# Reordering VectorE's and ScalarE's work inside one batch of a linear attention with squared queries and keys

### What is the reference?

```python
q, k, v = split(layernorm(x) @ Wqkv + bqkv)
q = q - q.mean(axis=2); k = k - k.mean(axis=2)
q2 = q * q; q2 = q2 / (q2.sum(axis=2) + 1e-7); q2 = l2norm(q2, axis=-1)     # per token
k2 = k * k; k2 = k2 / (k2.sum(axis=2) + 1e-7); k2 = l2norm(k2, axis=-2)     # per channel, over the tokens
kv = einsum('bnc,bnd->bcd', k2, v)
x = x + (v + einsum('bnc,bcd->bnd', q2, kv) / sqrt(512)) @ Wln + bln
```

### What was edited?

On VectorE, `kv`'s low part (and with it `split_k` and the norm's maximum) goes ahead of `normalise(b + 1)`, which moves behind `take_qk(b, 2)`; `weigh_q(done)` moves from in front of `take_vv(b, 2)` to behind `transpose_x(b + 1)`. On ScalarE, the squares of tile 3 move behind the high parts of `kvl`. No operation is added or left out.

```diff
-            def square(b, u):
+            def square(b, *ts):
-                w.wait_ge(k2_ev, (b - 1, u), b >= 1)
-                for t in (2 * u, 2 * u + 1):
+                w.wait_ge(k2_ev, (b - 1, ts[0] // 2), b >= 1)
+                for t in ts:
...
-                    square(b, 0)
+                    square(b, 0, 1)
...
                     fourth(b, 0)
-                    square(b, 1)
+                    square(b, 2)
                 if done >= 0:
                     w.wait_ge(kn_inv, done)
...                  # the high parts of kvl
                 if b < B:
+                    square(b, 3)
                     transpose_x(b + 1)
...
                     scale_k(b, 0)
-                if 1 <= b < B:
-                    normalise(b + 1)
                 if done >= 0:
                     w.wait_ge(kv_hi, done)
...                  # kv's low part, split_k(b, 0), the norm's maximum
                     take_qk(b, 2)
+                if 1 <= b < B:
+                    normalise(b + 1)
+                if b < B:
                     take_qk(b, 3)
-                if done >= 0:
-                    weigh_q(done)
-                if b < B:
                     take_vv(b, 2)
...                  # the low parts of kvl
                     take_vv(b, 3)
                     transpose_x(b + 1)
+                if done >= 0:
+                    weigh_q(done)
+                if b < B:
                     scale_k(b, 1)
                 if done >= 0:
                     take_y(done, 0)
```

### What did one profiled run look like?

How to read it: one execution, slowest core, us unless ns; L and a number is a source line. 1 busy time by engine, 2 the same in 40 slices (tenths; PEclk the granted TensorE clock), 3 DMA queues, 4 the chain that set the end, 5 groups by cost and what they waited for, 6 DMA issues and landing times.

```text
span 1688.3 us, 35759 instructions
## 1 busy us (share of the span) xinstructions
PE 1596.3 (95%) x12470; PEld 1339.4 (79%) x12470; DVE 1191.6 (71%) x2751; ACT 1069.0 (63%) x2702; POOL 522.3 (31%) x433
## 2 busy tenths in 40 slices
PE   5999989999999999999999999997999999999996
PEld 4888866777677777777776776775999999999995
DVE  6988947667777777677677767678775666666662
ACT  4555547666666765676666667667665666666664
POOL 3434400000210300301202103006576555554554
PEclk9999979999999999999999999999999999999998
DMA  3122110000110110200201102045699777777873
GB/s 99 38 88 76 38 63 2 1 26 2 38 54 1 58 35 1 76 17 15 78 1 41 52 2 82 11 146 172 161 248 254 198 170 171 181 174 172 185 160 38
DMA packets 94976, 144.54 MB, mean 86 GB/s; under 512 B 12576, under 2 KB 55120, under 8 KB 94800
## 3 DMA queue, kind: packets, MB, share of 16 engines
q1 hardware_dynamic: 64448, 102.19, 19.2%
q0 software_dynamic: 28896, 38.62, 12.1%
q10 hardware_dynamic: 1456, 1.44, 0.3%
HBM read 90.76 MB, written 51.46 MB: 84 GB/s over the span
## 4 chain that ended last, share of the span: by engine, by line
PE 56%; ACT 16%; DVE 10%; issue 3%; SPq 1%; DMA 1%; POOL 0%; ACTq 0%; DVEq 0%; POOLq 0%
PE ex_H L1759 13%; PE ex_Y L1774 12%; ACT xa_prob L1337 8%; PE xa_work L1177 6%; PE xa_work L1252 5%; PE xa_S L1206 4%; PE xa_work L1188 4%; PE xa_work L1235 4%; PE xa_work L1223 4%; ACT xa_probT L1351 3%; DVE xa_nmax L1455 3%; PE ex_X L1741 2%; DVE xa_prob L1467 2%; DVE xa_q1lo L1448 1%; ACT xa_probT L1348 1%
## 5 line engine op out<-in xcount | busy, mean ns | idle before, releaser
L1337 ACT ACTIVATE xa_prob<-xa_S,xa_nmax 128x512 f32<-128x512 f32 (+3 forms) x512 | 266.3, 535 | 131.2 <-DVE xa_nmax L1455 130.4
L1876 POOL DMA_INDIRECT out<-ex_y,ahead_bits x158 | 262.2, 1659 | 212.3 <-POOLq L1872 80.8
L1759 PE MATMUL ex_H<-ex_xT,ex_w 128*128 128x256 f32 x1896 | 249.5, 288 | 3.7 <-DVE ex_xT L1841 3.7
L1759 PEld LDWEIGHTS ex_H<-ex_xT,ex_w 128*128 128x128 f32 x1896 | 235.3, 194 | 4.0 <-issue 3.9
L1774 PE MATMUL ex_Y<-experts_w_hi,ex_hT 128*128 x1264 | 236.7, 280 | 0.9 <-issue 0.9
L1774 PEld LDWEIGHTS ex_Y<-experts_w_hi,ex_hT 128*128 128x128 f32 x1264 | 198.7, 188 | 1.1 <-issue 1.1
L1455 DVE TENSOR_REDUCE xa_nmax<-xa_S 128x2 f32<-128x1024 f32 (+3 forms) x256 | 197.9, 814 | 1.2 <-PE xa_S L1211 1.2
L1628 POOL DMA_INDIRECT expert_rows<-kept_xn,kept_rows x112 | 111.8, 998 | 275.4 <-DVE xa_prob L1467 251.1
L1351 ACT ACTIVATE xa_probT<-xa_work 128x512 f32<-128x512 f32 x256 | 139.8, 602 | 78.0 <-PE xa_work L1223 78.0
L1847 DVE TENSOR_TENSOR ex_hT<-ex_h,ex_hT 128x512 fp32r<-128x512 f32 x158 | 109.2, 693 | 106.1 <-ACT ex_hT L1799 105.9
L1774 PE MATMUL ex_Y<-experts_w_lo,ex_hT 128*128 x632 | 176.4, 279 | 0.0
(11 more groups left out here) (364 smaller groups left out, 3625.0 us busy)
## 6 DMA issues: line engine op xcount, KB each, us to landing
ex_w_raw<-in_w SPq DMA_DIRECT2D x29, 512.0 KB, 3.8
kept_x<-expert_rows SPq DMA_DIRECT2D x50, 273.0 KB, 4.6
ahead_ctx<-in_w SPq DMA_DIRECT2D x25, 512.0 KB, 4.1
ahead_x<-in_w SPq DMA_DIRECT2D x25, 512.0 KB, 4.1
kept_xn<-expert_rows SPq DMA_DIRECT2D x29, 273.0 KB, 4.4
experts_w_lo<-in_w SPq DMA_DIRECT2D x6, 1024.0 KB, 5.9
expert_rows<-ahead_spare SPq DMA_DIRECT2D x32, 136.5 KB
a_x<-in_x SPq DMA_DIRECT2D x8, 512.0 KB, 4.6
```

Source lines behind the costliest of these rows:

```text
L1337: m = act.activation(prob[n % 2][:, odd, PROB_AT[i]:PROB_AT[i] + width], SB[slot[at]][:, odd, col:col + width], ACT.Exp, bias=nmax[n % 2][ ...
L1759: m = pe.matmul(bank[:, (f % 2) * ROWS:(f % 2 + 1) * ROWS], ww[:, c, f * P:(f + 1) * P], xx[:, c, :], start=(i == 0), stop=(i == len(terms ...
L1876: pool.indirect_dma_start(out, bass.IndirectOffsetOnAxis(tail[j % NT][:, a, 0:1].bitcast(I32), 0), y[j % NY][:, a, :], None, compute_op=AL ...
```

### How fast was the old version?

| what | value |
|---|---|
| time, median of 3 runs (lowest to highest) | 1690.56 us (1689.83 to 1691.39) |
| the profiled execution's own time | 1690.09 us |
| its span | 1688.3 us |
| mean granted TensorE clock | 0.985 of full |

### What happened to the run time?

Run time went up by 0.55%.

| what | kernel before | changed kernel |
|---|---|---|
| time, median (lowest to highest) | 1690.25 us (1684.73 to 1693.45), 10 runs | 1698.61 us (1696.41 to 1706.23), 9 runs |
| ratio to before, 95% interval | | 1.0055 [1.0039, 1.0070] |
| span of the profiled execution | 1688.3 us | 1696.8 us |
| mean granted TensorE clock | 0.985 | 0.986 |

The account below looks back on a forecast made before the run. VectorE with the load of x was taken to close each 23.1 us round; take_y 0.9 us later less 0.3 us earlier start gave 0.6 us a round, about 4.5 us over seven rounds: 1695 us, between 1685 and 1700.

Parts of the forecast that it names:

- What closes the round: First attention, 23.1 us round: VectorE closes it with the load of x, released by the last take_y and awaited until 166.18.
- normalise takes over the hold-up of 1.9 us: VectorE: normalise (1.38 us) would start near 149.3 beside GpSimd's 2.40 us weight subtraction; about 1.9 us of hold-up passes to it.
- weigh_q absorbs both later operations of GpSimd: Behind the transposes, weigh_q's first two instructions absorb v subtraction and x addition; some 1.5 us follow the addition, before 0.41.
- less 0.3 us of earlier start: End of a round: take_y about 0.9 us later, less 0.3 us of earlier start, giving 0.6 us a round.
- The rival way: normalise runs before GpSimd, the 1.9 us vanish; 0.8 us a round gained, 5.6 us, 1685 us; faster by over 0.2%: 0.27.

### Why the prediction came out, and the term that was mis-sized

The prediction was 1695 us, slower by some 4.5 us, in a range of 1685 to 1700; the measured time is 1698.61 us, slower by 8.4 us (ratio 1.0055 [1.0039, 1.0070]). The direction and the mechanism were right, one term was too small, the sum did not follow from its terms, and one step was missing. Below, a round runs from the last output (take_y) of one batch to that of the next, mean of two rounds in one trace: 23.11 us in the kernel before, 24.12 us in the changed one.

**The main cause.** VectorE closes each round of the first attention together with the load of x that its last output releases, and its products, differences and scalings on SBUF alone are held up for as long as a GpSimd operation on SBUF runs. The change puts normalise, which the rest of the round needs, beside GpSimd's 2.44 us subtraction of weights: its four instructions take 3.46 us instead of 1.38. With that subtraction cut to 16 columns (and the rest cleared ahead of the loop), normalise took 1.37 us and a round fell from 24.12 to 22.47 us, 0.12 us less than a round of the kernel before with the same cut (22.59). So the rounds of the new order are not slower as such; they are slower by the collision. In the old order the same subtraction held an instruction of weigh_q for 1.9 us, but cost only 0.52 us a round (23.11 against 22.59), as without it VectorE waited 1.30 us for ScalarE's high part of kvl. In the new order tile 3's q and k come behind normalise, and ScalarE's squares, its high parts of x and v, GpSimd's addition of x and weigh_q follow on them, so the hold-up passes to the end of the round.

The Trainium skill, page "SBUF — State Buffer", section "SBUF: two separate sides", has a rule for this: the port pair that VectorE and GpSimd share is "an exclusive lock, not a bandwidth split", held for a whole instruction by whichever starts first, a GpSimd operation or one of VectorE's with two inputs in SBUF or in a mode with two ports. This case's traces agree: one instruction of normalise lasts up to 2.50 us, its neighbours 0.40 us, and in the round shown it ends at 155.93, 0.15 us behind GpSimd's.

**What closes the round: right.** The forecast took VectorE with the load of x, some 4.66 us behind the last output, for the chain. That stretch hardly changed (4.64 and 4.78 us in two rounds, before 4.54 and 4.66), and the stretch from the mean of x to the last output grew from 18.53 to 19.41 us, which is 0.88 us of the 1.01 that a round lost. From 60 to 215 us VectorE waited for no matmul.

**normalise takes over the hold-up of 1.9 us: right.** It took 2.08 us. It started 6.20 us behind the mean and GpSimd's subtraction 6.43 us, as forecast, and kvl's low part came 0.4 us earlier, within the 0.2 to 0.7 that the forecast had. With weigh_q put back where it was, and normalise and the squares still moved, a round took 23.72 us, 0.61 us over the kernel before, although VectorE was held only 0.2 us longer in all (3.7 us a round against 3.5).

**weigh_q absorbs both later operations of GpSimd: right.** Its first two instructions took 1.16 and 1.22 us. Behind the end of the x addition there followed 1.38 us of work up to the end of k2's scaling instead of 0.41, 0.97 us more; the forecast said 0.9. With normalise put back, and weigh_q and the squares still moved, a round took 23.24 us, only 0.13 us over the kernel before, since the addition then came 0.93 us earlier.

**The sum did not follow from its terms.** 1.5 us of work in place of 0.41 is 1.1 us and not 0.9, and seven rounds of 0.6 us are 4.2 us and not 4.5. With its own terms the forecast would have had 0.8 us a round and some 1696 us.

**The step that was mis-sized** is "less 0.3 us of earlier start". The forecast let GpSimd's addition of x end 0.3 us earlier in the round. It ended 15.86 us behind the start of the mean instead of 15.94, only 0.08 us earlier. VectorE's part of the gain was there: it had taken tile 3's v 0.41 us earlier in the round (12.25 us behind the mean instead of 12.66). ScalarE took 0.33 us of it away: it turned to v's high part 0.36 us behind that eviction instead of 0.03, as its squares of tile 3, moved by the change, and x's high parts stood in front. 0.97 - 0.08 = 0.89 us a round, in seven rounds 6.2 us; the traces have 6.63.

**The step that was missing** is the last stretch, where there is no new batch. The forecast counted seven rounds and nothing for it. There TensorE idled 3.00 us instead of 1.71 before it formed the last kv, the granted clock in those 24 matmuls was 0.62 instead of 1.00, and from the start of the first to the start of the last it took 4.26 us instead of 2.80. This adds the other 1.45 us. With weigh_q put back alone TensorE idled 1.74 us there and the stretch from batch 6's last output to batch 7's took 13.84 us, as in the kernel before (13.85; 15.30 in the changed one); with normalise put back alone it idled 3.04 us and the stretch took 15.37 us. So the longer wait comes with weigh_q's move. That the wait is what lowered the clock is not shown: it was not tried by itself, there is one trace of each kernel, and it isn't strict. Of the five kernels with weigh_q behind the transposes, which idled 2.68 to 3.04 us there, four then took 4.19 to 4.32 us for these matmuls, and one (weigh_q behind scale_k, 2.84 us) took 2.83 at a clock of 1.00, and its stretch 13.88 us. With the subtraction cut in the changed kernel these matmuls took 4.19 us and the stretch 14.01 us, against 12.67 us in the kernel before with the same cut. So this part of the loss does not go away with the collision.

**The rival way, normalise running through before GpSimd gets in, did not happen.** GpSimd's subtraction started while the first of normalise's four instructions ran, and the second was held. The forecast had priced that way at 0.8 us a round; with the subtraction cut, so that normalise was not held, the changed kernel's round was 0.64 us below that of the kernel before (22.47 against 23.11).

The other account, that TensorE's wait for the normalised x (up to 0.9 us in a round) is the loss, does not hold for the changed kernel. In the round shown ScalarE took the transposes 0.85 us after they had ended, behind its own squares, and from 60 to 215 us it never waited for a transpose. Putting weigh_q back left such waits (2.2 us in three rounds) and took off 0.40 us a round. Still open is how the 0.61 us a round that was left then divides: in the later of its two rounds VectorE's stretch from the mean to the last output was 18.92 us, 0.39 more than 18.53, and in the earlier one VectorE waited for TensorE's projections, 2.2 us in all.

### What carries over to other kernels?

Where VectorE and GpSimd work side by side, write down when each GpSimd operation on SBUF runs, and which VectorE instruction it falls beside: a reorder can pass a hold-up on to the next product or scaling that VectorE makes in SBUF alone, and the loss depends on what hangs on that one. What suits best beside a long GpSimd operation is an eviction from PSUM or a wait for something else: with normalise put back nothing was held beside the weight subtraction, and v's eviction took its usual 0.68 us in the middle of it. And a gain on a chain ends at the next release: taking 1.9 us of hold-up off VectorE in the kernel before gave 0.5 us a round, as ScalarE's part came next. A last round that has other work than the rest wants a look of its own: here it held 1.45 us of the 8.4.

### What did the runs show of the hardware that was not expected?

- A run of four VectorE instructions of 0.40 us, without a wait between them, did not keep GpSimd out: GpSimd's subtraction started at 153.34, while the first of them ran, and the second lasted 2.49 us, to 155.93.
- Small instructions are held like large ones: a product and a scaling of 128x4 elements took 1.16 and 1.22 us beside GpSimd's v subtraction and x addition, and 0.15 and 0.17 us with nothing beside them. In the kernel before, the reciprocal of 128x4 beside the x addition took its usual 0.18 us, and in no kernel were the statistics of x (0.41 us each) or the evictions from PSUM (0.68 us for 128x512) held. In the Trainium skill, page "SBUF — State Buffer", section "Who interferes with whom", products and sums of two tensors in SBUF contend with GpSimd's reads, and operations with a scalar can where they enter a mode with two ports; the held instructions of both kinds here agree with it.
- 24 matmuls behind 3.00 us of idle time ran at a granted clock of 0.62 and took 1.46 us longer than behind 1.71 us of idle time, at 1.00 (4.26 against 2.80 us from first start to last start); behind 2.84 us, in another kernel, they were as quick as before (2.83 us).
